# An expert stage on TensorE: one weight chunk split earlier, and the last expert's result handled in two slot halves

## The edit

The split of chunk 2 moves into the slot stage: ScalarE makes its high part in step 9 of the stage's steps 0 to 11, VectorE its low part behind the stage. Chunk 3 is then split behind the GELU of chunk 0 and chunk 4 behind that of chunk 1. In the last `second_products` the matmuls of k = 2, 3 run for the first 128 slots and then for the other 128, each half with a semaphore. The result of each half is kept, split and combined by itself: two instructions 128x128 in place of each one 128x256 on VectorE and ScalarE, and the six matmuls of the last `combine` in the order of the halves.

```diff
         def chunks_ahead(i):
-            return [N_EXP + m for m in {0: [2], 1: [3, 4]}.get(i, [i + 3]) if m < E * HC]
+            return [N_EXP + i + 3] if i + 3 < E * HC else []
...
# ScalarE, slot stage
                 if k in (7, 8):
                     combine_high(k - 7)
+                if k == 9:
+                    act.wait_ge(slot_mm, 4 * (MC - 1))
+                    hi_part(N_EXP + 2)
             combine_exp(PIECES_OF_ROWS - 1)
...
# ScalarE, end
-            out_high(E - 1)
+            for m in range(2):
+                act.wait_ge(last_kept, m + 1)
+                if m == 0:
+                    act.wait_ge(comb_mm, E - 1)
+                nc.scalar.activation(eo_16[0][:, m, :], eo[(E - 1) % 2][:, m, :], ACT.Copy).then_inc(last_out_hi, 1)
...
# VectorE, behind the slot stage
+            lo_part(N_EXP + 2)
             dve.wait_ge(b2_scaled, 2)
             for i in range(E * HC):
...
# VectorE, end
-            keep_out(E - 1)
-            out_low(E - 1)
+            def keep_last(m):
+                dve.wait_ge(last_mm, m + 1)
+                dve.wait_ge(eo_lo, E - 2)
+                nc.vector.scalar_tensor_tensor(eo[(E - 1) % 2][:, m, :], psum[:, 4 + m, 0:OWN], 1.0 / UP,
+                                               b2_rows[1][:, (E - 1) % 4 * OWN:((E - 1) % 4 + 1) * OWN],
+                                               ALU.mult, ALU.add).then_inc(last_kept, 1)
+            def last_low(m):
+                dve.wait_ge(last_out_hi, m + 1)
+                nc.vector.tensor_tensor(eo_16[1][:, m, :], eo[(E - 1) % 2][:, m, :], eo_16[0][:, m, :],
+                                        ALU.subtract).then_inc(last_out_lo, 1)
+            for m in range(2):
+                keep_last(m)
+            for m in range(2):
+                last_low(m)
...
# TensorE, second_products: all chunks but the last as before; the last
+                    for k in range(2):
+                        for m in range(2):
+                            part(k, m)
+                    pe.wait_ge(hid_lo, i + 2)
                     for m in range(2):
-                        slots = slice(m * P, (m + 1) * P)
-                        last = product(psum[:, 4 + m, 0:OWN], [x_[:, k, slots] for x_ in hid_16[i % 2]],
...
-                last.then_inc(second_mm, 1)
+                        for k in range(2, CT):
+                            last = part(k, m)
+                        last.then_inc(last_mm, 1)
...
+            def combine_last(m):
+                pe.wait_ge(last_out_hi, m + 1)
+                for i in range(2):
+                    nc.tensor.matmul(psum[:, 7, :], eo_16[0][:, m, :], comb_16[i][:, 2 * (E - 1) + m, :],
+                                     start=False, stop=False)
+                pe.wait_ge(last_out_lo, m + 1)
+                last = nc.tensor.matmul(psum[:, 7, :], eo_16[1][:, m, :], comb_16[0][:, 2 * (E - 1) + m, :],
+                                        start=False, stop=m == 1)
+                if m == 1:
+                    last.then_inc(comb_mm, 1)
             second_products(E * HC - 1)
-            combine(E - 1)
+            pe.wait_ge(comb_lo, E)
+            for m in range(2):
+                combine_last(m)
```

More of the change, by code:

```diff
@@ L392, in program @@
         comb_mm = sem("comb_mm")
+        last_mm = sem("last_mm")
+        last_kept = sem("last_kept")
+        last_out_hi = sem("last_out_hi")
+        last_out_lo = sem("last_out_lo")
         out_scaled = sem("out_scaled")
@@ L1986, in second_products, with part @@
                     pe.wait_ge(eo_kept, e)
-                for k in range(CT):
-                    if i == E * HC - 1 and k == 2:
-                        pe.wait_ge(hid_lo, i + 2)
-                    for m in range(2):
-                        slots = slice(m * P, (m + 1) * P)
-                        last = product(psum[:, 4 + m, 0:OWN], [x_[:, k, slots] for x_ in hid_16[i % 2]],
-                                       [x_[:, CT * hc + k, :] for x_ in second_16[e % 2]],
-                                       hc == 0 and k == 0, hc == HC - 1 and k == CT - 1)
-                last.then_inc(second_mm, 1)
+                def part(k, m):
+                    slots = slice(m * P, (m + 1) * P)
+                    return product(psum[:, 4 + m, 0:OWN], [x_[:, k, slots] for x_ in hid_16[i % 2]],
+                                   [x_[:, CT * hc + k, :] for x_ in second_16[e % 2]],
+                                   hc == 0 and k == 0, hc == HC - 1 and k == CT - 1)
+                if i < E * HC - 1:
+                    for k in range(CT):
+                        for m in range(2):
+                            last = part(k, m)
+                    last.then_inc(second_mm, 1)
+                else:
+                    for k in range(2):
+                        for m in range(2):
+                            part(k, m)
+                    pe.wait_ge(hid_lo, i + 2)
+                    for m in range(2):
+                        for k in range(2, CT):
+                            last = part(k, m)
+                        last.then_inc(last_mm, 1)
             def combine(e):
@@ L2008, in combine @@
                     last = nc.tensor.matmul(psum[:, 7, :], eo_16[1][:, m, :], comb_16[0][:, 2 * e + m, :],
-                                            start=False, stop=e + m == E)
+                                            start=False, stop=False)
                 last.then_inc(comb_mm, 1)
```

## The computation

```python
x = x + cross_attention(layernorm(x), ctx)         # ctx (2, 8192, 512), x (2, 512, 512)
x = x + self_attention(layernorm(x))               # 16 heads, decay weights
# soft mixture of experts, E = 8 experts, 256 slots each, hidden 2048
xn, sn = rmsnorm(layernorm(x), gamma), rmsnorm(slot_embeds, slot_gamma)
logits = einsum('bnd,esd->bnes', xn, sn)
dispatch = softmax(logits, axis=1)
combine = softmax(logits.reshape(b, n, e * s), axis=-1)
slots = einsum('bnd,bnes->besd', xn, dispatch)
h = gelu(einsum('besd,edh->besh', slots, w1) + b1)
eo = einsum('besh,ehd->besd', h, w2) + b2
x = x + einsum('bmd,bnm->bnd', eo.reshape(b, e * s, d), combine)
```

## The kernel as it stood

| | before |
|---|---|
| time, median of 3 | 793.03 us |
| profiled execution: its time, its span | 792.73 us, 790.9 us |
| spans of the eight cores | 788.9 to 790.9 us |
| TensorE matmul busy | 771.8 us (98%) |
| VectorE, ScalarE, GpSimd busy | 77%, 57%, 28% |
| granted TensorE clock, each core | 0.999 to 1.000 of full speed |

### One profiled run, no edit

How to read it: one execution, slowest core, us unless ns; L and a number is a source line. 1 busy time by engine, 2 the same in 40 slices (tenths; PEclk the granted TensorE clock), 3 DMA queues, 4 the chain that set the end, 5 groups by cost and what they waited for, 6 DMA issues and landing times.

```text
span 790.9 us, 13954 instructions; the slowest of 8 cores (788.9 to 790.9 us)
## 1 busy us (share of the span) xinstructions
PE 771.8 (98%) x5855; PEld 496.7 (63%) x5855; DVE 608.5 (77%) x703; ACT 452.4 (57%) x629; POOL 219.4 (28%) x114
## 2 busy tenths in 40 slices
PE   8999999999999999999989989999999999999997
PEld 5544444465444444456678755555788988988896
DVE  6977877788888998977889888667686865685662
ACT  4112211218565887643689836645786676777673
POOL 0000000000999999930067503222800000000000
PEclk9999999999999999999999999999999999999999
DMA  6833453140686466562770002002537258536710
GB/s 185 230 106 107 116 150 106 54 107 1 167 230 185 136 167 195 141 167 77 193 189 29 2 2 80 1 1 93 173 108 242 97 195 267 178 126 231 222 46 14
DMA packets 24158, 101.20 MB, mean 128 GB/s; under 512 B 2592, under 2 KB 9248, under 8 KB 13856
## 3 DMA queue, kind: packets, MB, share of 16 engines
q1 hardware_dynamic: 24096, 100.31, 43.0%
HBM read 97.94 MB, written 2.36 MB: 127 GB/s over the span
## 4 chain that ended last, share of the span: by engine, by line
PE 85%; DVE 7%; ACT 4%; issue 2%; DMA 1%; SPq 0%; POOL 0%; DVEq 0%; ACTq 0%
PE psum L1549 27%; PE psum L1551 27%; PE psum L1550 27%; DVE A L1274 2%; ACT A L823 1%; PE psum L1800 1%; DMA raw<-in_ctx_stream 1%; PE psum L2004 1%; PE psum L1889 1%; DVE head_min L1268 1%; PE psum L1580 1%; PE psum L1785 1%; DVE S L1036 0%; PE psum L2008 0%; DVE bn L1014 0%
## 5 line engine op out<-in xcount | busy, mean ns | idle before, releaser
L668 ACT ACTIVATE whi<-raw 128x2048 f16<-128x2048 f32 x47 | 89.6, 1907 | 171.4 <-PE psum L1551 143.3
L1005 DVE SCALAR_TENSOR_TENSOR wlo<-raw,whi 128x2048 f16<-128x2048 f32 (+1 forms) x48 | 112.8, 2350 | 38.3 <-ACT whi L668 38.3
L617 POOL TENSOR_TENSOR run_sum<-run_sum,S 128x512 f32<-128x512 f32 x61 | 136.4, 2235 | 5.8
L1549 PE MATMUL psum<-A,whi 128*128 128x512 f16 (+1 forms) x304 | 108.5, 357 | 1.0 <-DVE wlo L1045 0.7
L1551 PE MATMUL psum<-A,wlo 128*128 128x512 f16 (+1 forms) x304 | 108.4, 357 | 0.0
L1550 PE MATMUL psum<-A,whi 128*128 128x512 f16 (+1 forms) x304 | 108.4, 357 | 0.0
L1549 PE MATMUL psum<-S 128*128 128x128 f16 (+2 forms) x416 | 88.7, 248 | 3.6 <-DVE S L1036 2.1
L1549 PE MATMUL psum<-whi,A 128*128 128x512 f16 x240 | 91.0, 379 | 0.0
L1551 PE MATMUL psum<-whi,A 128*128 128x512 f16 x240 | 91.0, 379 | 0.0
L1550 PE MATMUL psum<-wlo,A 128*128 128x512 f16 x240 | 91.0, 379 | 0.0
L1550 PE MATMUL psum<-S 128*128 128x128 f16 (+2 forms) x416 | 88.7, 248 | 0.0
(11 more groups left out here) (202 smaller groups left out, 1642.7 us busy)
## 6 DMA issues: line engine op xcount, KB each, us to landing
raw<-in_ctx_stream SPq DMA_DIRECT2D x29, 1024.0 KB, 5.8
raw<-in_first_stream SPq DMA_DIRECT2D x16, 1024.0 KB, 11.3
A<-in_first_stream SPq DMA_DIRECT2D x16, 1024.0 KB, 15.6
S<-in_second_stream SPq DMA_DIRECT2D x8, 1024.0 KB, 6.5
S<-in_slot_embeds SPq DMA_DIRECT2D x4, 1024.0 KB, 9.8
S<-in_slot_turned SPq DMA_DIRECT2D x4, 1024.0 KB, 9.4
raw<-in_square_stream SPq DMA_DIRECT2D x4, 1024.0 KB, 6.0
S<-stack_rows SPq DMA_DIRECT2D x32, 128.0 KB, 4.1
```

Of the source, the lines that this page charges most:

```text
L617: nc.gpsimd.tensor_tensor(run_sum[:, :], other, S[:, tile, :], ALU.add).then_inc(sum_kept, 1)
L668: nc.scalar.activation(flat(w[weight_buffer(n)][0]), raw[u], ACT.Copy, scale=1.0 if n == N_WQ else UP).then_inc(ahead_hi if n in AHEAD els ...
L1005: last = nc.vector.scalar_tensor_tensor(lo, raw[u][:, cols], UP, hi, ALU.mult, ALU.subtract)
L1549: nc.tensor.matmul(out_, lhs[0], rhs[0], start=start, stop=False)
```

## On the chip

Run time stayed within half a per cent, down by 0.23%.

| | before | after |
|---|---|---|
| median of all runs | 794.78 us (13 runs) | 791.38 us (13 runs) |
| ratio of the undisturbed runs | 1 | 0.9977, 95% interval 0.9967 to 0.9987 |
| span of the profiled execution | 790.9 us | 789.6 us |
| TensorE matmul busy | 771.8 us | 771.6 us |

The medians hold some runs in which two or more cores had a lower clock; the ratio leaves them out. It stands for 0.0023 x 793 = 1.8 us saved, between 1.0 and 2.6. The forecast was 1.6 us.

A forecast was written before the change was run, and what follows sets the result against it. The prediction took the expert stage to be bound by TensorE, busy 98% of the span. It summed 793.03 - 1.1 (chunk 2 gap) - 0.5 (last result) = 791.4 us, between 790.5 and 792.4.

The forecast's parts named there:

- The gap ahead of chunk 2: Where TensorE takes up chunk 2: its 1.14 us idle is a wait for VectorE's low part, closed by splitting earlier.
- What that would bring: Expert stage at chunk 2: the earlier split saves 1.1 us, with no later TensorE wait in the stage taking it back.
- a margin: First hidden chunk: its low part is ready only some 0.3 us before TensorE wants it.
- The forecast's slower time: Step 9's copy delays exponentials, GELU table and first GELU; 1.6 us reaches TensorE, the end saves nothing: 793.6 us.
- The price on ScalarE: Slot stage, step 9: a weight copy of about 1.9 us delays the slot copy about 0.9 us, nothing on TensorE's path.
- The last result: Last expert's end, TensorE idle 1.06 us: halves start the first combine matmul about 0.6 us earlier, saving 0.5 us.
- The first term: Saving from splitting chunk 2 earlier, at TensorE's gap ahead of that chunk: 1.1 us.
- the other: Saving from handling the last expert's result by halves, at TensorE's gap ahead of the last combine: 0.5 us.

## Looking back

### Why the prediction was right or wrong

**What was measured, and its cause.** The change made the kernel faster by 1.8 us of 793 (ratio 0.9977, interval 0.9967 to 0.9987). Two gaps of TensorE account for 1.3 us of it: from the load of the GELU table to the end of the span the slowest core took 223.4 us before and 222.1 after. With the earlier split of weight chunk 2 alone this stretch was 222.8 us, with the last expert's result handled in halves alone 222.8 us: each brings 0.6 us, or slightly more, and they add. Of the first part's gain a new wait of TensorE had taken half back, since VectorE and GpSimd hold each other up: with GpSimd's last sums cut short the stretch was 221.5 us.

**The gap ahead of chunk 2: read rightly.** The forecast took the idle time of 1.14 us, which the profile puts down to issue, for a wait for VectorE's low part of the chunk (the float16 remainder of the split), since that ended 0.1 us before TensorE went on. With the split made earlier the gap was gone. Its size was read slightly low, from the idle time: from the last second product to the first matmul of chunk 2 it was 575.77 - 574.41 = 1.36 us before and 0.05 after, so 1.3 us lay there and not 1.1.

**What that would bring: the step that failed.** The forecast said 1.1 us saved, the low part "falls into idle time of VectorE", and "I see no later wait of TensorE in the stage that would take it back". A wait of 0.53 us appeared ahead of the second products of chunk 0. It moved them 0.6 us back, and the net was 0.7 us where chunk 2 starts and 0.6 us in the mean stretch of the kernel with this part alone. VectorE was idle where the low part went, but GpSimd was not: it was adding up the combine rows. The sum that started 0.06 us behind the low part took 3.34 us in place of 1.27, GpSimd ended at 574.6 in place of 571.7 us, and so the low part of the first hidden chunk (of the GELU's output), which had started just as GpSimd ended, now met it and took 1.81 us in place of 1.23. With the last four of GpSimd's sums cut to 16 columns the low part took 1.23 us, TensorE's wait was gone, chunk 2 started the full 1.3 us earlier than in the kernel before, and the stretch was 221.5 us. With the load that was in flight held back instead, the low part still took 1.82 us and nothing moved.

The forecast also gave this low part a margin, ready "only some 0.3 us before TensorE wants it", and looked only for what ScalarE might do to it. There was no margin. In the kernel before it ended at 571.64 + 1.23 = 572.87 us and the first second product started at 573.13, 0.26 us later; in the kernel after it ended at 573.45 and TensorE, which was waiting for it, started at 573.72, 0.27 us later. So the 0.3 us are the hand-over from VectorE to TensorE, and the 0.58 us by which the low part grew reached TensorE whole. The forecast's slower time subtracts this margin too; it also adds up to 793.5 us and not 793.6, and that case did not come.

The sign was in the trace of the kernel before: an instruction of VectorE that also reads two operands from SBUF, twice in the slot stage while GpSimd was adding, and once after GpSimd was done (timeline of the kernel before):

```profile
556.26 1.27 POOL L646 TENSOR_TENSOR run_max<-run_max,S 128x512 f32<-128x512 f32 x1 [0.25 <-ACT S L888]
556.91 1.70 DVE L1430 TENSOR_TENSOR S<-S 128x1024 f16<-128x1024 f32 x1
...
559.89 1.27 POOL L646 TENSOR_TENSOR run_max<-run_max,S 128x512 f32<-128x512 f32 x1
560.27 1.98 DVE L1430 TENSOR_TENSOR S<-S 128x1024 f16<-128x1024 f32 x1
...
582.85 1.23 DVE L1430 TENSOR_TENSOR S<-S 128x1024 f16<-128x1024 f32 x1
```

One form, 1.70 and 1.98 us beside a busy GpSimd and 1.23 without. The Trainium skill, SBUF — State Buffer, section "Who interferes with whom", says that VectorE and GpSimd share a pair of ports that one of them holds for a whole instruction, that a VectorE instruction with two inputs in SBUF meets a GpSimd instruction that reads SBUF there, and that the order of issue decides who is held. By that rule the trace agrees: whichever began second was the one that got longer, GpSimd's sum at 566.28 us, VectorE's low part at 571.64 us. The same section says that DMA never contends with a compute engine; the 1.81 and 1.82 us with and without the load agree.

**The price on ScalarE: right.** The copy of the chunk's high part was to start at 559.2, end near 561.1 and move nothing on TensorE's path. From ScalarE's timeline after the change:

```profile
559.09 1.90 ACT L672 ACTIVATE A<-A 128x2048 f16<-128x2048 f32 x1
560.89 0.59 ACT L886 ACTIVATE S<-psum 128x512 f16<-128x512 f32 x1
```

The slot copy began 0.7 us later than before, where 0.9 was forecast, VectorE still took it up at 562.16 us, and the GELU table was loaded at the same 567.50 us.

**The last result: mechanism right, size slightly low.** Forecast were a first combine matmul 0.6 us earlier and 0.5 us saved; the idle time fell from 1.06 to 0.48 us. Half the columns take 0.3 us where the whole took 0.43. The 0.1 to 0.2 us allowed for the second half coming late did not occur, since the six matmuls of the combine follow one another at 0.22 us; hence 0.6 us.

**The sum.** The forecast saving of 1.6 us stands against 1.3 us in the traces and 1.8 us (1.0 to 2.6) in the times. The first term was 1.1 us against the 0.6 to 0.7 that it brought, the other 0.1 us short. That the time lay so near the forecast is in part luck: it does not make the first term right. Where the 0.5 us between traces and times come from stays open: the interval holds 1.3 us, and in one execution the cores reach the table load 2 us apart before and 3 us apart after, in a part of the program that the change nearly leaves alone.

### What to carry to other kernels

Before moving work into the idle time of VectorE, look at GpSimd in the same stretch: here VectorE's instructions with two inputs in SBUF and GpSimd's sums took turns. The cost showed as a longer instruction of the one that started second, and it reached TensorE only through an instruction 5.4 us behind the one that was moved. Compare the length of one instruction form with GpSimd busy and idle; the trace of the kernel before already has both. And before taking the time between a result and its use for a margin, ask whether it is the hand-over itself: the 0.26 us here stayed when TensorE was plainly waiting. For savings of a tenth of a per cent, measure from a landmark behind the noisy part of the program to its end: here that stretch agreed between cores to 0.1 us as a rule and 0.3 at worst, while the intervals of the whole time were 1.6 to 2.6 us wide.

### What the runs showed that was not expected

- GpSimd and VectorE held each other up instruction by instruction. A GpSimd sum of 16 columns took 0.22 us alone and 2.29 us behind a VectorE instruction of 2.28 us; one of 512 columns took 1.27 and 3.34 us, the same 2.07 us more. In turn VectorE's low parts went from 1.23 to 1.81 us and from 2.29 to 3.36 us.
- VectorE's instructions with an input in PSUM were not lengthened: the slot stage's subtraction of 1024 columns from PSUM took 1.21 us while GpSimd was adding and 1.21 us at 543.82 us, before GpSimd's first sum.
- A full DMA load of 414 GB/s made no difference to VectorE's instruction beside it: 1.81 us with it, 1.82 us without.
